# A graph layer with gathered edges: three chunks in place of two, a straight unit stage, and two half units in some groups

## The edit

The chunks become three, of 216, 80 and 36 tiles with 5, 2 and 1 slot tiles per unit, so a unit has eight slot tiles as before. That leaves 309 gathered groups. The sort takes 17 rounds, and 165 groups remain for the unit stage. The unit stage is written out straight, without loops. The 192 half units behind the first unit are dealt over its groups: 27 groups take two, and in those VectorE scores the first of the two at the head of the group, ahead of its one-hots. A pair of output blocks now takes seven groups. GpSimd's loop over the rounds stays, with five groups behind it. Set-up, sort and spread loop over three chunks; the two small chunks share a bank of PSUM and a step of the spread round.

```diff
-    CHUNKS = 2
-    CAPS = (5, 3)
-    TILES_OF = (192, 96)
+    CHUNKS = 3
+    CAPS = (5, 2, 1)
+    TILES_OF = (216, 80, 36)
...
-    UNIT_ROUNDS = (BLOCKS - 1) // 2
+    FIRST_UNIT_GROUP = (SORT_ROUNDS + 1) * SLOTS
+    UNIT_GROUPS = EDGE_GROUPS - FIRST_UNIT_GROUP
+    DOUBLE_GROUPS = HALVES * (BLOCKS - 1) - UNIT_GROUPS
...
-    PAIR_FIRST = 3
-    PAIRS = UNIT_ROUNDS - PAIR_FIRST
+    PAIRS = 21
+    PAIR_GROUPS = 7
+    FIRST_PAIR_GROUP = EDGE_GROUPS - PAIRS * PAIR_GROUPS
...
+        def unit_groups():
+
+            g = FIRST_UNIT_GROUP
+            for u in range(1, BLOCKS):
+                doubled = u * DOUBLE_GROUPS // (BLOCKS - 1) - (u - 1) * DOUBLE_GROUPS // (BLOCKS - 1)
+                for m in range(doubled, HALVES):
+                    yield g, HALVES * u + m, doubled and m == 1
+                    g += 1
+
+        def pair_stage(g):
+
+            if g < FIRST_PAIR_GROUP:
+                return 0, -1
+            return divmod(g - FIRST_PAIR_GROUP, PAIR_GROUPS)
...
-            with pool.Fori(0, EDGE_ROUNDS) as r:
...
+            with pool.Fori(0, EDGE_GROUPS // SLOTS) as r:
                 for k in range(SLOTS):
...
+                    gather_group(r, k)
+            for k in range(EDGE_GROUPS % SLOTS):
+                gather_group(EDGE_GROUPS // SLOTS, k)
...
+            for g, s, doubled in unit_groups():
+                p, stage = pair_stage(g)
+
+                def unit_part():
+                    if doubled:
+                        h_out(s - 2)
+                    h_out(s - 1)
+                    if stage == 2:
+                        pair_gates(p + 1)
+                    if stage == 6:
+                        norm_pair(p + 1, 16 * (p + 1))
+
+                regular(g, absolute, unit_part)
+                next_block(s)
...
+            def gather(s):
+                u = s // HALVES
+                pe.wait_ge(block_lo_set, u + 1)
+                pe.wait_ge(onehot_row_set, 2 * (u + 1))
+                pe.wait_ge(unit_scored, s + 1)
+                pe.wait_ge(h_edge_set, s + 1)
+                gather_unit(pe, u % 2, s % HALVES).then_inc(unit_psum, 1)
+
+            def onehots_of(s):
+                pe.wait_ge(unit_weighted, s + 2)
+                transpose_unit(pe, s // HALVES % 2, s % HALVES).then_inc(unit_onehot_psum, 1)
+
+            def sum_half(s):
+                pe.wait_ge(unit_weighted, s + 3)
+                pe.wait_ge(h_edge_set, s + 3)
+                sum_unit(pe, s % HALVES).then_inc(unit_summed, 1)
...
-            for first, rounds, tail in PARTS:
-                with pe.Fori(0, rounds) as r:
...
+            for g, s, doubled in unit_groups():
+                p, stage = pair_stage(g)
+
+                def unit_part():
+                    if doubled:
+                        pe.wait_ge(weighted_set, absolute(g - 2))
+                        onehots_of(s - 2)
+                        gather(s - 1)
+                        sum_half(s - 2)
+                    gather(s)
+
+                regular(g // SLOTS, 0, g % SLOTS, counts_of(g // SLOTS), windows_of(g // SLOTS), unit_part, lambda: onehots_of(s - 1))
+                sum_half(s - 1)
...
-            for first, rounds, tail in PARTS:
-                with dve.Fori(0, rounds) as r:
...
+            for g, s, doubled in unit_groups():
+                p, stage = pair_stage(g)
...
+                def unit_part():
+                    next_unit(s)
+                    score_half(s)
...
+                if doubled:
+                    score_half(s - 1)
+                regular(g // SLOTS, 0, g % SLOTS, counts_of(g // SLOTS), windows_of(g // SLOTS), unit_part)
```

More of the change, by code:

```diff
@@ L71, in gnn_layer @@
     RANK_ROUNDS = tuple(-(-n // ROUND_TILES) for n in TILES_OF)
-    FIRST_ROUND = (0, RANK_ROUNDS[0])
+    FIRST_ROUND = tuple(sum(RANK_ROUNDS[:c]) for c in range(CHUNKS))
     SORT_ROUNDS = sum(RANK_ROUNDS)
@@ L76, in gnn_layer @@
     BATCHES = 2 * SORT_ROUNDS
-    TILE_OF = (0, TILES_OF[0])
+    TILE_OF = tuple(sum(TILES_OF[:c]) for c in range(CHUNKS))
     GROUPS_OF = tuple(slice(TILE_OF[c] // TILES, (TILE_OF[c] + TILES_OF[c]) // TILES) for c in range(CHUNKS))
@@ L84, in gnn_layer @@
     SLOT_TILES = tuple(UNITS * cap for cap in CAPS)
-    PART_UNITS = UNITS // 2
-    PART_TILES = tuple(PART_UNITS * cap for cap in CAPS)
+    PARTS_OF = (2, 1, 1)
+    PART_TILES = tuple(n // parts for n, parts in zip(SLOT_TILES, PARTS_OF))
+    PART_AT = tuple(2 * sum(PARTS_OF[:c]) for c in range(CHUNKS))
     EDGE_GROUPS = GROUPS - CHUNK_GROUPS
-    UNIT_ROUNDS = (BLOCKS - 1) // 2
+    FIRST_UNIT_GROUP = (SORT_ROUNDS + 1) * SLOTS
+    UNIT_GROUPS = EDGE_GROUPS - FIRST_UNIT_GROUP
+    DOUBLE_GROUPS = HALVES * (BLOCKS - 1) - UNIT_GROUPS
     BLOCK_COUNTS = CHUNKS * BLOCKS
     PAIR_BLOCK = 4
-    PAIR_FIRST = 3
-    PAIRS = UNIT_ROUNDS - PAIR_FIRST
+    PAIRS = 21
+    PAIR_GROUPS = 7
+    FIRST_PAIR_GROUP = EDGE_GROUPS - PAIRS * PAIR_GROUPS
     PAIR_STEPS = 18
@@ L99, in gnn_layer @@
     assert REST_N <= STEP and all(n <= 4 for b, n in REST_BLOCKS)
-    assert CHUNK_GROUPS % SLOTS == 0 and HALVES == 4 and UNITS == 2 * PART_UNITS and max(PART_TILES) <= P
-    assert EDGE_GROUPS // SLOTS == SORT_ROUNDS + 1 + UNIT_ROUNDS and BLOCKS == 2 * UNIT_ROUNDS + 1
+    assert HALVES == 4 and max(PART_TILES) <= P and UNITS % max(PARTS_OF) == 0 and sum(PARTS_OF) == 4
+    assert 0 <= DOUBLE_GROUPS < BLOCKS - 1 and FIRST_PAIR_GROUP >= FIRST_UNIT_GROUP + 4
     ctx = ExitStack()
@@ L203, in gnn_layer @@
         rest_norm = norm_words(REST_N + 2)
-        assert BATCH == 10 and RANKS + 4 * CHUNK_TILES <= 2 * W and RANKS + 2 * BATCH * BLOCKS <= 2 * W
+        assert BATCH == 10 and RANKS + 3 * CHUNK_TILES <= 2 * W and RANKS + 2 * BATCH * BLOCKS <= 2 * W
         PIECES = 3
@@ L213, in gnn_layer @@
         lo_dl_slots = [carve(parts, 2 * sum(SLOT_TILES[:c]), [2, SLOT_TILES[c]], f32) for c in range(CHUNKS)]
-        slots_T = carve(parts, 2 * sum(SLOT_TILES), [CHUNKS * 4, P], bf16)
+        slots_T = carve(parts, 2 * sum(SLOT_TILES), [2 * sum(PARTS_OF), P], bf16)
         AFTER = 2 * ROW
-        assert AT_TILE + FILL * SLOT_TILES[0] <= AFTER and 2 * sum(SLOT_TILES) + CHUNKS * 2 * P <= AFTER
+        assert AT_TILE + FILL * SLOT_TILES[0] <= AFTER and 2 * sum(SLOT_TILES) + sum(PARTS_OF) * P <= AFTER
         h_edge = carve(parts, AFTER, [2, 2, D], f32)
@@ L293, in gnn_layer @@
         ps_count = psum[:, BANK:BANK + BLOCK_COUNTS + 1]
-        SLOT_BANKS = (7, 5)
-        ps_slots = [psum[:, b * BANK:b * BANK + 2 * n] for b, n in zip(SLOT_BANKS, SLOT_TILES)]
-        ps_slotsT = [psum[:, b * BANK:(b + 1) * BANK].rearrange("c (i n) -> c i n", n=P) for b in SLOT_BANKS]
+        SLOT_AT = (7 * BANK, 5 * BANK, 5 * BANK + 2 * SLOT_TILES[1])
+        ps_slots = [psum[:, at:at + 2 * n] for at, n in zip(SLOT_AT, SLOT_TILES)]
+        ps_slot_banks = [psum[:, 7 * BANK:7 * BANK + 2 * SLOT_TILES[0]], psum[:, 5 * BANK:5 * BANK + 2 * (SLOT_TILES[1] + SLOT_TILES[2])]]
+        ps_slotsT = [psum[:, at:at + 2 * parts * P].rearrange("c (i n) -> c i n", n=P) for at, parts in zip((7 * BANK, 5 * BANK, 5 * BANK + 2 * P), PARTS_OF)]
         ps_unit = [psum[:, b * BANK:(b + 1) * BANK].rearrange("p (t f) -> p t f", f=2 * D) for b in (1, 5)]
@@ L491, in windows_at, with absolute @@
             return [eng.snap(r * 64 + (base * 2 + j + 1) * 32, min_val=32, max_val=64 * EDGE_ROUNDS) for j in range(2)]
[L493 to L506, removed]
+        def absolute(g):
+            return g + LEAD
+        def unit_groups():
[9 more added lines that the diff above has]
+            return divmod(g - FIRST_PAIR_GROUP, PAIR_GROUPS)
         def chunk_of(t):
-            return 0 if t < CAPS[0] else 1
+            return sum(t >= sum(CAPS[:c + 1]) for c in range(CHUNKS))
         def spread_onehot(eng, g_local, out_onehot):
@@ L776, in _ @@
                     for c in range(CHUNKS):
-                        of_chunk = slot_rows[:, :, :].rearrange("v (i u t) n -> v i u t n", i=2, t=UNIT_TILES)[:, :, :, sum(CAPS[:c]):sum(CAPS[:c + 1]), :]
+                        of_chunk = slot_rows[:, :, :].rearrange("v (i u t) n -> v i u t n", i=PARTS_OF[c], t=UNIT_TILES)[:, :, :, sum(CAPS[:c]):sum(CAPS[:c + 1]), :]
                         for v in range(2):
-                            for i in range(2):
-                                sp.dma_start(of_chunk[v, i], slots_T[0:PART_TILES[c], 4 * c + 2 * v + i, :]).then_inc(rows_stored, 16)
+                            for i in range(PARTS_OF[c]):
+                                sp.dma_start(of_chunk[v, i], slots_T[0:PART_TILES[c], PART_AT[c] + PARTS_OF[c] * v + i, :]).then_inc(rows_stored, 16)
                 if k == 5:
-                    sp.wait_ge(rows_stored, 16 * 4 * CHUNKS)
+                    sp.wait_ge(rows_stored, 16 * 2 * sum(PARTS_OF))
                     load_slots(0)
@@ L798, in _ @@
             sp.sem_inc(pair_stored, 16)
-            for first, rounds, tail in PARTS:
[L800 to L813, removed]
```

(256 more changed lines are left out.)

16 lines of the change are left out of this document (6 added, 10 removed).

## What the kernel has to compute

```python
# x: 6250 x 128; src, dst: 200000 edges, sorted by dst (dst = 6250 * uniform**2, so low nodes have most edges)
h = relu(ln(x @ W1 + b1, g1, bt1))
h_src = h[src]
ef = concatenate([h_src, h[dst]], axis=1)
edge_weights = sigmoid(relu(ef @ We1 + be1) @ We2 + be2)[:, 0]
aggr = segment_sum(edge_weights[:, None] * h_src, dst, num_segments=6250)
gate = sigmoid(concatenate([h, aggr], axis=-1) @ Wg + bg)
out = layernorm(x + ln(gate * aggr + (1.0 - gate) * h, g2, bt2))
```

## The kernel as it stood

| | |
|---|---|
| median of 3 runs | 1728.93 us (1725.23 to 1731.74) |
| profiled execution, its span | 1728.02 us, 1726.2 us |
| TensorE busy, share of the span | 1293.1 us, 75% |
| VectorE | 1294.0 us, 75% |
| GpSimd | 1245.8 us, 72% |
| ScalarE | 805.1 us, 47% |
| chain that ended last: GpSimd, issue, VectorE, DMA, TensorE | 57%, 22%, 8%, 5%, 4% |
| mean granted TensorE clock | 0.898 |

### Profiler output for the unedited kernel

How to read it: one execution, slowest core, us unless ns; L and a number is a source line. 1 busy time by engine, 2 the same in 40 slices (tenths; PEclk the granted TensorE clock), 3 DMA queues, 4 the chain that set the end, 5 groups by cost and what they waited for, 6 DMA issues and landing times.

```text
span 1726.2 us, 49950 instructions
## 1 busy us (share of the span) xinstructions
PE 1293.1 (75%) x12484; PEld 1123.9 (65%) x12485; DVE 1294.0 (75%) x6296; ACT 805.1 (47%) x2701; POOL 1245.8 (72%) x1304
## 2 busy tenths in 40 slices
PE   6747877776776677587878777778877887788884
PEld 6735554555555555486777777777776777777773
DVE  7889998888888888475667776777766676677775
ACT  4643332222222222365555555555555555565554
POOL 4277777777777777777777777777777777777772
PEclk9979898888988888899889999998999899998987
DMA  6675555555555555666666666666666666666663
GB/s 170 198 214 158 149 158 151 151 147 152 153 148 152 147 153 149 176 200 181 183 183 186 184 185 192 189 185 186 185 183 183 183 195 190 184 184 186 184 185 91
DMA packets 224139, 298.21 MB, mean 173 GB/s; under 512 B 47110, under 2 KB 169946, under 8 KB 223806
## 3 DMA queue, kind: packets, MB, share of 16 engines
q0 software_dynamic: 61440, 167.85, 34.4%
q1 hardware_dynamic: 161568, 128.76, 26.3%
q10 hardware_dynamic: 992, 0.33, 0.1%
HBM read 280.48 MB, written 15.64 MB: 172 GB/s over the span
## 4 chain that ended last, share of the span: by engine, by line
POOL 57%; issue 22%; DVE 8%; DMA 5%; PE 4%; POOLq 1%; ACT 1%; DVEq 1%; SPq 0%; ACTq 0%
POOL region L904 57%; DMA region<-node_table,idx_stage 3%; DMA idx_stage<-src_idx 1%; PE psum L560 1%; DVE relu_dot L545 1%; PE psum L535 1%; DVE psum L540 1%; DVE parts L577 0%; POOLq L901 0%; PE psum L1183 0%; DVE stats L1433 0%; DMA b_table<-parts 0%; DVE parts L576 0%; PE psum L1175 0%; DVEq L1576 0%
## 5 line engine op out<-in xcount | busy, mean ns | idle before, releaser
L904 POOL DMA_INDIRECT region<-node_table,idx_stage x1280 | 1226.3, 958 | 421.5 <-issue 413.3
L550 ACT ACTIVATE weight<-score,be_bc 128x4 f32<-128x4 f32 x321 | 95.5, 297 | 725.9 <-DVE relu_dot L545 714.3
L560 PE MATMUL psum<-weighted,region 128*128 128x128 f32 x2576 | 410.4, 309 | 1.6 <-ACT weighted L554 1.6
L535 PE MATMUL psum<-b_window,onehotT 128*128 128x128 bf16 x3840 | 304.4, 236 | 139.7 <-DVE onehotT L519 138.8
L554 ACT ACTIVATE weighted<-psum,weight 128x128 f32<-128x128 bf16 x1284 | 366.0, 368 | 16.6
L560 PEld LDWEIGHTS psum<-weighted,region 128*128 128x128 f32 x2576 | 364.1, 218 | 1.7 <-ACT weighted L554 1.7
L535 PEld LDWEIGHTS psum<-b_window,onehotT 128*128 128x128 bf16 x3840 | 254.3, 106 | 158.4 <-DVE onehotT L519 155.5
L545 DVE SCALAR_TENSOR_TENSOR relu_dot<-psum,we_bc 128x128 bf16<-128x128 f32 x1284 | 296.6, 287 | 65.6 <-issue 46.3
L540 DVE TENSOR_TENSOR psum<-psum,region 128x512 f32<-128x512 f32 x321 | 222.2, 692 | 142.1 <-SPq L748 140.6
L523 PE MATMUL psum<-ident_bf,onehotT 128*128 128x128 bf16 x1284 | 132.8, 229 | 103.1 <-ACT weighted L554 101.1
L590 PE MATMUL psum<-parts 128*128 128x256 bf16 x1176 | 196.1, 276 | 13.4 <-DVE parts L1675 11.4
(11 more groups left out here) (192 smaller groups left out, 1531.3 us busy)
## 6 DMA issues: line engine op xcount, KB each, us to landing
node_bc<-node_rows SPq DMA_DIRECT2D x323, 128.0 KB
b_window<-b_table SPq DMA_DIRECT2D x323, 96.0 KB
parts<-slot_rows SPq DMA_DIRECT2D x50, 512.0 KB
region<-node_table,idx_stage POOLq DMA_INDIRECT x1280
parts<-node_table SPq DMA_DIRECT2D x50, 128.0 KB
b_table<-parts SPq DMA_DIRECT2D x7, 672.0 KB, 5.8
node_table<-h_all SPq DMA_DIRECT2D x7, 448.0 KB, 3.4
node_table<-aggrT SPq DMA_DIRECT2D x7, 448.0 KB, 3.0
```

Of the source, the lines that this page charges most:

```text
L535: last = eng.matmul(ps_z[i][:, t, :], onehotT[:, i, t, :], b_window[:, window, k, :], start=(k == 0), stop=(k == 2))
L560: last = eng.matmul(ps_sum, ring[:, slot * TILES + t, D:2 * D], weighted[:, i, t, :], start=(t == 0), stop=(t == TILES - 1))
L904: pool.indirect_dma_start(out=ring[:, k * TILES + t, :], out_offset=None, in_=table[:, :], in_offset=bass.IndirectOffsetOnAxis(ap=idx_stag ...
```

## Measured

Run time went down by 2.9%.

The changed kernel takes 1678.74 us (median of 4 runs, 1678.07 to 1678.79) against 1728.31 us (median of 4) before: a ratio of 0.9712, 95% interval 0.9693 to 0.9731. That is 49.6 us less; the prediction was 1674 us, 55 us less.

The account below looks back on a forecast made before the run. The prediction took GpSimd's stream of 1280 indirect gathers to bound the kernel. Removing 44 gathers at 1.2575 us, with nothing added for set-up and tail, gave 1728.9 - 55 = 1674 us, range 1664 to 1694.

Parts of the forecast that it names:

- The step on the price of a gather: GpSimd's gather stream, sort and unit stages: 44 gathers removed at 1.2575 us each save 55 us, all on the path.
- The step that more work per group stays off the path: Unit stage: work added per half unit falls on TensorE and VectorE, off the path as long as they follow.
- TensorE's mean per unit group: Unit stage: claimed to rise from 4.0 to 4.3 us, within the 5.04 us of a group's gathers.
- five groups gain some 8 us on the gathers: VectorE after a loop-head stall: five groups catch up some 8 us, more than a doubled group should lose.
- nothing was added for the tail: Set-up and tail, the tail lying behind the last gather: the forecast added no time for either.
- The straight code: Unit stage without loops: removes VectorE's loop-head stalls, hidden before the change, and brings nothing by itself.

## Looking back

### Why the prediction was right, and where 5 us went

**The main cause: 44 gathers less in GpSimd's stream.** GpSimd issues its gathers one after another, about 0.95 us each with 0.30 us between, and that stream set the pace before and after. The stream took 1618.4 us for 1280 gathers and 1564.4 us for 1236. With the chunks cut back to 288 tiles, and all the rest of the change kept, the kernel took 1732.3 us, 53.6 us more than the changed one, with a stream of 1618.1 us. That is more than the whole gain of 49.6 us: the rest of the change, there with 8 doubled groups, costs some 5 us (1732.3 us against 1727.47 us for the kernel before on the same chip). The Trainium skill (Perfetto Trace Analysis, "What DMA-bound means") names the issuing engine's track as one of the things that a DMA-bound kernel can be bound on, with the window there being the making of descriptors and not the movement of data. The trace agrees on the bound and on the window: the last gather of the kernel before is a slice of 0.94 us whose rows landed 5.19 us after its start, and the DMA engines' busy share was only 0.55 in the sort stage and 0.67 in the unit stage. The Trainium skill's section calls such a track solid slices. Here 0.30 us of issue stand between two gathers and GpSimd is 72% busy, so a track with gaps can be the bound.

**The step on the price of a gather held.** 55 us were forecast, from 1.2575 us for each gather; the stream shrank by 54.0 us, 1.23 us for each. With the slot rows asked for earlier the same 1236 gathers took 1561.7 us in the profiled execution, 2.7 us less, so the price is known only to some 0.06 us.

**The step that more work per group stays off the path held for the stream, but its margin was misread.** TensorE's mean per unit group was put at 4.3 us; 249.23 us over 59.5 groups (238 gathers) are 4.19 us, and the gathers kept their 238 in 300 us. The forecast also said that five groups gain some 8 us on the gathers, more than a doubled group loses, so that the engines catch up. They did not. It was read from two groups after a loop's head, which took 2.85 and 3.54 us (by these nearer 9 us for five) and had no wait for slot rows in them. A doubled group needs the next unit's slot rows, asked for only at that group's own head, and they land 5.0 to 6.6 us later (the loads on the chain that ended last). VectorE's wait for slot rows rose from 34.5 to 121.6 us, and its wait for landed gathers in the unit stage, the sign that it was early, fell from 80.9 to 4.2 us; with the slot rows asked for one group earlier it was 100.6 us. The ring, filled up to six groups ahead, hid this from GpSimd (3.4 us of waits for a free slot in the whole run) until the last gather.

**The step that failed: nothing was added for the tail.** From the end of the last gather to the end of the span the kernel took 30.6 us before and 36.7 us after. With the engines behind at the last gather, work that used to run while the last rows landed came after. The last group's first addition on VectorE began 6.8 us after the last gather's end (1646.78 against 1639.93 us), before 4.3 us. And four matmuls on TensorE, the product of h and its half of the gate's weights, came onto the chain (L1384 x4 below), then VectorE's three additions of the chunk sums (the first is L1860):

```profile
1648.82 2.91 PE psum L1384 x4
1651.73 0.22 PE psum L531 x4
1651.95 0.96 PE psum L568 x8
...
1653.88 0.36 DVE aggrT L1860
...
1657.06 1.14 PE psum L1384 x2
```

Before, the same four matmuls ran while the last gather was landing (from 1694.64 to 1699.83 us), and were not on the chain:

```profile
1698.72 1.67 PE L1372 MATMUL psum<-hT_all,wg_sb 128*128 128x512 f32 x4
```

The chunk additions ran before while the last group was scored (at 1702.54 us), off the chain too. From the start of the last group's sum on TensorE (1651.95 us above) to the start of the gate's second product (1657.06 us) it took 5.1 us after, 3.1 us before. With the slot rows asked for earlier, and nothing else altered, the median was 1673.45 us, and the profiled execution, the fastest of four, had a tail of 31.2 us with that stretch at 3.1 us. That comes near the predicted 1674 us, in a kernel that the prediction was not made for. Dealing the doubled groups one unit earlier left 1678.01 us and a tail of 36.2 us, so moving that group does not help; the late loads are the reason. With 1280 gathers and only 8 doubled groups the tail was 36.7 us too, though VectorE was early in most of the unit stage: its last doubled group waited 6.33 us for slot rows, and the chain that ended last ran from that load to the end. One late load close to the end is enough.

**The straight code.** It was forecast to remove VectorE's stalls at the loop heads without bringing time by itself. It did remove them (120.6 us of issue waits before VectorE's two instructions at a loop's head became 1.4 us before the one that still shows any), and the run with 1280 gathers and straight code was 0.24% slower than before (0.14 to 0.34%), not faster.

### What to carry to other kernels

When one engine issues a stream at a fixed price, a change is worth the number of issues that it removes, as long as the engines that follow keep the stream's pace; here they did, with TensorE busy for 4.19 us of the 5.04 us that a group's gathers take. But look at how early those engines are (their waits for the stream), since a ring hides their lateness only until the stream ends, and then it appears in the tail. When two steps are merged into one, look at each load that was issued one step ahead of its use: the merged step now asks for it and uses it at once, and the load must move to where its buffer becomes free.

### What the runs showed of the hardware that was not expected

In the kernel before, a loop's head cost VectorE much more than a jump: 3.75 us ahead of the first instruction of the round at 1256.05 us, and 2.04 us again ahead of the third:

```profile
1259.06 0.29 DVE L545 SCALAR_TENSOR_TENSOR relu_dot<-psum,we_bc 128x128 bf16<-128x128 f32 x1 [2.04 <-issue]
```

The Trainium skill (Advanced Engine Details and Errata, "Control Flow Timing") puts an unconditional branch at about 51 ns and a compare with a branch at about 108 ns. VectorE's timeline shows far more at the head of these long rounds, so most of the price lies in something else than the branch; in what, no run here separates. With the rounds written out straight the longest such wait before a group's first instruction was 0.3 us, and the two instruction queues on the profile's page moved 1.23 and 0.68 MB in the whole span, against 0.26 and 1.01 MB before.
